# Softmax attention: value matmuls of 32 columns, with rounds of zero-weight matmuls ahead of them

**Trace summary.** One profiled execution on the slowest core, in us unless ns is written; L12 is line 12 of the kernel. 1 busy time (PEld: TensorE's weight loads), 2 busy tenths in 40 slices (PEclk: granted clock), 3 DMA queues, 4 the chain that ended last, 5 costly groups with the idle time before them and its releaser, 6 DMA issues. The chain is left out here.

```text
span 3094.5 us, 40220 instructions
## 1 busy us (share of the span) xinstructions
PE 2470.3 (80%) x13102; PEld 1186.1 (38%) x13102; DVE 1722.4 (56%) x3824; ACT 1704.2 (55%) x3827; POOL 546.3 (18%) x699
## 2 busy tenths in 40 slices
PE   2789877878689987777878897878787898787777
PEld 1227412535323732253532462235452255224444
DVE  1754574656383466456547346564746735657473
ACT  0464365766355435666726543576663643577574
POOL 0112102121021211313001121130301122012120
PEclk9789677898887967889878896799997879799898
DMA  5201210000110121000011021000002012100000
GB/s 198 64 26 46 56 42 1 1 1 4 54 42 21 46 56 42 1 1 1 5 54 42 23 72 48 23 1 1 1 8 67 26 50 72 32 12 1 1 1 31
DMA packets 95302, 98.43 MB, mean 32 GB/s; under 512 B 12864, under 2 KB 79680, under 8 KB 94656
## 3 DMA queue, kind: packets, MB, share of 16 engines
q1 hardware_dynamic: 90992, 87.32, 9.5%
q0 software_dynamic: 4096, 8.40, 1.0%
HBM read 52.03 MB, written 42.86 MB: 31 GB/s over the span
## 5 line engine op out<-in xcount | busy, mean ns | idle before, releaser
L1240 ACT ACTIVATE stage_memory<-banks 128x512 f32<-128x512 f32 x1024 | 543.5, 598 | 344.7 <-PE banks L874 341.8
L1577 DVE TENSOR_REDUCE mx<-banks 128x1 f32<-128x512 f32 x896 | 561.0, 684 | 195.1 <-PE banks L861 193.8
L890 PE MATMUL banks<-stage_memory 128*16 128x512 f32 x2048 | 334.4, 732 | 81.6 <-ACT stage_memory L1256 81.2
L874 PE MATMUL banks<-stage_memory 51*128 51x512 bf16 x1024 | 366.8, 452 | 33.0 <-ACT stage_memory L1240 33.0
L861 PE MATMUL banks<-stage_memory 48*128 48x512 bf16 x896 | 343.1, 467 | 47.8 <-DMA stage_memory<-scr_parts 25.2
L1343 ACT ACTIVATE stage_memory<-banks,lm,nrm 128x192 f32<-128x192 f32 (+1 forms) x512 | 249.1, 513 | 0.2
L1743 POOL TENSOR_TENSOR rs<-ve,mhalf 128x4 f32<-128x4 f32 x49 | 49.7, 1016 | 1029.1 <-DVE ve L1416 1027.0
L1769 POOL TENSOR_TENSOR stage_memory<-stage_memory,tab 128x512 f32<-128x512 f32 x128 | 162.7, 1272 | 352.7 <-ACT stage_memory L1301 332.4
L1687 DVE TENSOR_REDUCE lm<-banks 128x4 f32<-128x768 f32 (+1 forms) x128 | 112.5, 879 | 147.9 <-PE banks L1070 147.6
L861 PEld LDWEIGHTS banks<-stage_memory 48*128 48x128 bf16 x896 | 64.7, 98 | 322.7 <-DVE mx L1577 173.9
L1611 DVE TENSOR_TENSOR stage_memory<-stage_memory,banks 128x352 f32<-128x352 f32 (+1 forms) x144 | 78.9, 548 | 160.8 <-PE banks L953 62.0
(11 more groups left out here) (227 smaller groups left out, 4763.3 us busy)
## 6 DMA issues: line engine op xcount, KB each, us to landing
stage_memory<-scr_parts SPq DMA_DIRECT2D x256, 96.0 KB, 2.6
scr_parts<-stage_memory SPq DMA_DIRECT2D x34, 384.0 KB, 2.6
scr_parts<-stage_memory SPq DMA_DIRECT2D x34, 256.0 KB, 2.9
stage_memory<-scr_x SPq DMA_DIRECT2D x24, 256.0 KB, 3.3
mw<-in_moe_w SPq DMA_DIRECT2D x1, 4900.0 KB, 21.4
scr_parts<-stage_memory SPq DMA_DIRECT2D x34, 128.0 KB, 2.8
scr_y<-stage_memory SPq DMA_DIRECT2D x8, 448.0 KB, 3.0
fw<-in_ffn_w SPq DMA_DIRECT2D x1, 3114.0 KB, 27.8
```

The source lines that it names most:

```text
L874: mm(bank[(3, 4, 6)[v % 3]][:, :], kst[rows_k, n, pair, t * 128:(t + 1) * 128], qst[rows_k, n, pair, :], start=True, stop=True).then_inc(s ...
L890: r = mm(bank[5][32 * hh:32 * hh + 16, :], vaug[u][:, t, GRP * g + hh, :], pt[(v + k) % PTB], start=(t == 0), stop=(t == NT - 1))
L1240: fn(pt[v % PTB], bank[(3, 4, 6)[v % 3]][:, :], ACT.Exp, scale=float(DH) ** -0.5) \
L1577: nc.vector.tensor_reduce(mx[n % 2][:, c:c + 1], bank[i % 3][:, :], axis=AX.X, op=ALU.max).then_inc(a_mx, 1)
```

**Starting point.**

| | before |
|---|---|
| time, median of 3 runs | 3073.45 us (3070.12 to 3078.41) |
| the profiled execution's own time | 3096.2 us |
| its span | 3094.5 us |
| mean granted TensorE clock | 0.848 of full speed |
| TensorE matmul busy | 2470.3 us (80%) |
| VectorE busy | 1722.4 us (56%) |
| ScalarE busy | 1704.2 us (55%) |
| GpSimd busy | 546.3 us (18%) |

**Task.**

```python
        logits = jnp.einsum('bhsd,bhtd->bhst', q, k) / (math.sqrt(Dh) * T)
        att = jax.nn.softmax(logits, axis=-1)
        out = jnp.einsum('bhst,bhtd->bhsd', att, v)
...
        def l2norm(t):
            return t / jnp.clip(jnp.linalg.norm(t, axis=-1, keepdims=True), 1e-12)
```

**Patch.** The value matmuls take 32 columns in place of 16: the 16 of their head and the 16 that lie behind them in memory, which are the next head's (the last head keeps 16). Ahead of the values of key tiles 1, 2 and 3 come three rounds (four in the last two units) of four bf16 matmuls with weights of zero, 512 queries wide, which add nothing to the same sums. The zeros are a new block of 32 columns in the selector constants. Apart from that, in the windowed attention the clipping of the squared norms is now a maximum taken over pairs with a constant, instead of an operation with a scalar.

```diff
+ADDED = 3
+ADDED_LAST = 4
...
-SEL_SIZES = [("h", 2 * 128), ("ident", 128), ("mask", 192), ("before", 128), ("all", 128)]
+SEL_SIZES = [("h", 2 * 128), ("ident", 128), ("mask", 192), ("before", 128), ("all", 128), ("zero", 32)]
...
+        sq2 = sb("sq2", [128, 2, LH, 2])
...
+                step(nc.vector.memset(sq2[:, :, :, :], 1e-24))
...
+                        def rows_of(head):
+
+                            return 16 if head == H - 1 else 32
+
                         def weigh_values(n, t):
 
                             u, g = divmod(n, NG)
                             v = n * 16 + t * GRP
+                            if t:
+                                for _ in range(ADDED if n + 2 < NU else ADDED_LAST):
+                                    for hh in TURN:
+                                        m = rows_of(GRP * g + hh)
+                                        mm(bank[5][32 * hh:32 * hh + m, :], SEL("zero")[:, 0:m], selb[:, 0:S], start=False, stop=False)
                             pe.wait_ge(e_done, l * NU * 16 + v + GRP)
...
                             for k, hh in enumerate(TURN):
-                                r = mm(bank[5][32 * hh:32 * hh + 16, :], vaug[u][:, t, GRP * g + hh, :],
+                                head = GRP * g + hh
+                                m, a = rows_of(head), (t * H + head) * 16
+                                r = mm(bank[5][32 * hh:32 * hh + m, :], vaug[u].rearrange("p t h c -> p (t h c)")[:, a:a + m],
                                        pt[(v + k) % PTB], start=(t == 0), stop=(t == NT - 1))
...
-                            link(nc.vector.tensor_reduce(a, by_head(sqr[m % 2]), axis=AX.X, op=ALU.add))
-                            ts(a, a, 1e-24, None, ALU.max).then_inc(f_ss, 1)
+                            link(nc.vector.tensor_reduce(sq2[:, m % 2, :, 0], by_head(sqr[m % 2]), axis=AX.X, op=ALU.add))
+                            nc.vector.tensor_reduce(a, sq2[:, m % 2, :, :], axis=AX.X, op=ALU.max).then_inc(f_ss, 1)
```

**Effect.** Change in run time: +3.0%.

The changed kernel takes 3159.81 us, the median of 4 runs (3150.28 to 3166.49), against 3071.78 us before: a ratio of 1.0295 with a 95% interval of 1.0251 to 1.0338. It is slower by 88 us.

The account below looks back on a forecast made before the run. The prediction took TensorE at its lowered clock to bound the full attentions; roughly 4 us saved in the first and 17 in the second, 21 a turn, 84 over four turns, gave 2990 us, range 2910 to 3090.

Parts of the forecast that it names:

- The price of a unit: Full-clock units of the two full attentions: nine added rounds cost about 2 us, taking a unit from 12.06 to about 13.9.
- hold the clock near 1.0: Both full attentions: the array activity of the added rounds keeps TensorE's clock near 1.0 from early in each attention.
- narrow value matmuls: TensorE in the full attentions: the clock falls in stretches with these; a tile's take 1.05 us full clock, 1.91 low.
- units of 16 to 17 us: Slow units of the full attentions: they come down to about 14 us with the rounds added.
- its own prices: Units of a turn's full attentions: 12.06 to about 13.9 us, 16 to 17 to about 14, last two about 11.
- 4 and 17: One turn: roughly 4 us saved in the first full attention and 17 in the second, 21 together.
- The last units: Last two units, without maxima: TensorE's idle time there can hide rounds; they come down to about 11 us.
- The stated way to the other side: Clock doesn't react to zero weights; 64 units each pay 2 us or more, ending near 3200 us; slower 0.18.

**Why the prediction was wrong.**

**The main cause.** The zero rounds stand in TensorE's own order between the scores that ScalarE and VectorE wait for, and they cost more than the clock gives back. Without them, with the wide value matmuls and the new clipping kept, the kernel took 3072.35 us, a ratio of 1.0004 to before; with them 3159.81. The balance is over the eight attentions of the two traces, each from its first copy of the sums to its last: 814.4 us before, with 321 of them at the low clock, and 880.4 after, with 193. Units of the same work at different clocks (12.07 and 13.36 us, 8.06 and 12.92) show 0.38 us lost for each us at the low clock before, and such a pair of the changed kernel 0.47. So the kernel before lost about 122 us to its low clock, and the changed one still loses about 91. The refund is some 31 us. What is left of the lengths, 692 us before and 789 after, is the work at the full clock: it grew by 97. The difference, 66 us, is what the windows show. The two parts are estimates: with the 0.40 us that other units of the changed kernel show, the refund is 45 and the cost 111, and the difference stays.

**The price of a unit was right.** The prediction put nine rounds at about 2 us, and took an early unit at the full clock from 12.06 us to 13.9; it measured 13.76, in nearly every such unit. Other units at the full clock paid other prices: a fourth one 1.33 us (14.48 to 15.81), a second to last one 2.51 (11.50 to 14.01).

**The clock was not held.** The step that failed first, and that weighed most by the balance above, was that the rounds would hold the clock near 1.0 from early in each attention. They took the low-clock time from 321 to 193 us, not to near zero. The prediction held narrow value matmuls to be what lets the clock fall; but with the values at 32 columns and no rounds, the low-clock time was 327 us. The clock falls behind the pause at the end of a unit, where TensorE waits for the copy of the sums, and in some units just before that for ScalarE to read another stage's step; no round stands in that pause. The granted clock fell within 3 us of the copy at 34 of the 48 unit ends in the windows of before, and at 21 of 48 of after. TensorE's timeline of the changed kernel, with idle time and releaser last:

```profile
192.40 0.38 PE L865 MATMUL banks<-stage_memory 48*128 48x512 bf16 x1
193.41 0.28 PE L796 MATMUL banks<-cst,mx 128*16 128x128 f32 x1 [0.64 <-ACT XC L1174]
195.07 1.56 PE L905 MATMUL banks<-stage_memory 128*32 128x512 f32 x8 [1.38 <-ACT stage_memory L1271]
```

and windows over the same stretch, granted clock third from the end:

```profile
192.00:194.00 2.00, 1.05 (x6) 0.20 (x5) 1.71 (x3) 1.84 (x5) 0.00 (x0) 1.00 0.00 0
194.00:196.00 2.00, 0.93 (x8) 0.19 (x8) 0.00 (x0) 0.93 (x3) 1.20 (x4) 0.88 0.00 0
196.00:198.00 2.00, 2.00 (x11) 0.61 (x7) 0.80 (x2) 0.76 (x2) 0.19 (x1) 0.50 0.02 4
```

Waits of 0.64 and 1.38 us, and the clock is at its low level of 1.2 GHz right after them, though TensorE is then busy without a break. The Trainium skill, "TensorE: Matmul & The Clock Gate", section "HAM oscillation — how this bites in real kernels", tells of the same pattern: waits between groups of matmuls, there for DMA, send the clock down, and the way back up is paid each time. This trace agrees with the pattern, with shorter pauses than that page's. Not every such pause was followed by a fall here; that filling these pauses would hold the clock was not tried.

**The low clock was overpriced.** The prediction took units of 16 to 17 us for units that would come to 14 with the clock held. But much of their length is not the clock's: the fourth unit of an attention carries other stages' steps, and takes 15.81 us in the changed kernel though its clock is 1.00 throughout. Before, without rounds, one of these ran at 1.00 too:

```profile
922.93:937.41 14.48, 12.10 (x77) 3.25 (x77) 11.35 (x20) 11.41 (x24) 1.39 (x4) 1.00 0.01 3
```

With each us at the low clock costing 0.38 us, the whole 321 us were worth about 122, hardly more than the 97 that the rounds cost. Even a clock held at 1.0 throughout would, by this balance, have saved about 25 us (11 if the rounds cost 111), not 84. The way from there to a loss of 66 is the larger part of the miss, and that is the clock that was not held. The sum was loose too: put on the traced units of the first turn, its own prices save about 1 us in the first attention and 10 in the second, not 4 and 17, if the long first unit of the second (21.52 us), for which it gave no price, is left out.

**The last units had no slack.** The prediction let the rounds hide in TensorE's idle time there and put such a unit at 11 us. The second to last takes 14.01 at the full clock; with the rounds taken out, one at the full clock took 11.50. ScalarE's timeline in late units at the full clock, before (idle time ahead of each group last):

```profile
2758.93 2.06 ACT L1240 ACTIVATE stage_memory<-banks 128x512 f32<-128x512 f32 x4 [0.31 <-PE banks L874]
2761.30 2.06 ACT L1240 ACTIVATE stage_memory<-banks 128x512 f32<-128x512 f32 x4 [0.31 <-PE banks L874]
```

and after:

```profile
512.26 2.06 ACT L1255 ACTIVATE stage_memory<-banks 128x512 f32<-128x512 f32 x4 [1.17 <-PE banks L878]
515.49 2.06 ACT L1255 ACTIVATE stage_memory<-banks 128x512 f32<-128x512 f32 x4 [1.17 <-PE banks L878]
```

A key tile takes 3.23 us where it took 2.37, and ScalarE's wait for scores grows by the same 0.86 us, the four rounds. TensorE's idle time was there, but it lies ahead of a tile's last score, which waits for a bank that ScalarE frees. It is as long as it was, 0.47 us; TensorE before and then after:

```profile
2759.58 0.39 PE L874 MATMUL banks<-stage_memory 51*128 51x512 bf16 x1 [0.47 <-ACT stage_memory L1240]
```

```profile
509.68 0.39 PE L878 MATMUL banks<-stage_memory 51*128 51x512 bf16 x1 [0.47 <-ACT stage_memory L1255]
510.00 1.05 PE L893 MATMUL banks<-selb 128*32 128x512 bf16 x16
```

The rounds stand behind that wait and ahead of the next tile's scores, and push them back.

**The stated way to the other side came half true.** The prediction feared that the clock would not react to zero weights and put that end near 3200 us. The time went that way, but for another reason: the clock did react, from 321 us at the low level to 193, and with ones in half of the weight columns the kernel took 3156.08 us, with 196 us at the low clock against 193, so the zeros were not the trouble, as far as half of the columns tells.

**What to carry to other kernels.**

Before paying matmuls for a higher clock, price both sides from the rows: the same unit of work at the full and at the low clock gives what a us at the low clock really costs (here 0.38 us), and that times all the low-clock time is about the most there is to win. Then look where in the order the added work stands: idle time of an engine absorbs only what comes at the point where it idles, and work put ahead of an instruction that others wait for is paid in full. Here the rounds lost in early units (12.07 to 13.76 us) and in late ones (11.50 to 14.01), and one round per key tile lost less than three: 3094.63 us against 3159.81.

**What the runs showed that was not expected.**

A round of four bf16 matmuls of 32 columns and 512 queries costs about 0.22 us at the full clock: four of them add 0.86 us to a late key tile. Doubling the columns of the f32 value matmuls changed neither their busy time (334.4 and 336.6 us) nor the low-clock time (321 and 327 us). And one round per key tile brought the low-clock time down to 237 us, while three or four brought it only to 193; the attentions then took 819.8 us, against 817.8 without rounds and 880.4 with three or four.
